# A 129th weight column for the inner norm's mean, squares on ScalarE, and 21 plain scatters in a sorted two-expert layer

## The diff under test

W2 and b2 get a 129th column that holds minus the mean of their row (ScalarE, 16 copies with an accumulator ahead of round one, one for b2), so that the second layer's matmuls yield minus the mean of the output beside it. In round one rows carry 129 columns through the VectorE sums, and sorted rows are 393 instead of 392 words. In round two the inner norm's `bn_stats` and `bn_aggr` on VectorE are gone; ScalarE makes the sum of squares with a Square that has an accumulator. The factor C goes into gamma, beta and eps. Whole tiles are 21 instead of 13. Spins ahead of round one are 25 instead of 16, and the orders of TensorE, ScalarE and VectorE in the rounds are new.

```diff
-    WHOLE = (3, 4, 7, 8, 10, 13, 16, 17, 18, 19, 20, 21, 22)
+    WHOLE = (0, 1, 3, 4, 5, 6, 7, 8, 9, 10, 11, 12, 14, 15, 16, 17, 18, 19, 20, 21, 22,)
+    CM = C + 1
+    MID = CM
+    MEAN = MID + C
+    X1 = MEAN + 1
+    AT = X1 + C
...
+                if q == 2:
+                    act.wait_ge(s_b2, 16)
+                    a.activation(b2_used[:], b2_rows[:, 0:C], ACT.Copy, scale=-1.0 / C,
+                                 accum_out=b2_rows[:, C:CM]).then_inc(s_b2m, 1)
...
+            def square(s):
+                act.wait_ge(s_res, s + 1)
+                a.activation(xin[:, s % NT, :], rows3[:, s, MID:MEAN], ACT.Square, bias=rows3[:, s, MEAN:X1],
+                             accum_out=mv2[:, s, 0, 1:2]).then_inc(s_sq2, 1)
...
-            a.activation(psGamma, gamma[:], ACT.Copy).then_inc(s_affine, 1)
-            a.activation(psBeta, beta[:], ACT.Copy).then_inc(s_affine, 1)
+            a.activation(psGamma, gamma[:], ACT.Copy, scale=float(C)).then_inc(s_affine, 1)
+            a.activation(psBeta, beta[:], ACT.Copy, scale=ROOT_C).then_inc(s_affine, 1)
+            act.wait_ge(s_w2, 16)
+            for k in range(E * HC):
+                ins = a.activation(xin[:, k, :], w2_all[:, k, 0:C], ACT.Copy, scale=-1.0 / C, accum_out=w2_all[:, k, C:CM])
+            ins.then_inc(s_w2m, 1)
             act.preload_act_table(ACT.Sqrt)
             tile_pipeline([(1.11, xT_copy), (2.55, relu)])
-            tile_pipeline([(3.08, lambda s: xT_copy(SLOT_TILES + s)), (4.4, lambda s: relu(SLOT_TILES + s)),
-                           (7.01, deviation, SLOT_TILES + BEHIND),
-                           (9.88, shifted_x1), (9.64, outer)])
+            tile_pipeline([(3.01, lambda s: xT_copy(SLOT_TILES + s)), (4.62, lambda s: relu(SLOT_TILES + s)),
+                           (6.54, square), (6.65, deviation, SLOT_TILES + BEHIND),
+                           (9.83, shifted_x1), (9.71, outer)])
...
-                    t.matmul(psE[n % 2][:, 0:C], hT[:, n % 3, j * P:(j + 1) * P],
-                             w2f[:, bass.ds(e * (HC * C) + j * C, C)], start=(j == 0), stop=False)
+                    t.matmul(psE[n % 2][:, 0:CM], hT[:, n % 3, j * P:(j + 1) * P],
+                             w2f[:, bass.ds(e * (HC * CM) + j * CM, CM)], start=(j == 0), stop=False)
...
-            keep_clock_up(16)
-            pe.wait_ge(s_w2, 16)
+            keep_clock_up(25)
+            pe.wait_ge(s_w2m, 1)
...
-            tile_pipeline([(0.55, turn), (1.86, hidden), (3.47, lambda s: second(s, first_expert[s]))])
+            tile_pipeline([(-1.8, turn), (-0.9, hidden), (0.5, lambda s: second(s, first_expert[s]))])
             keep_clock_up(28)
-            tile_pipeline([(3.72, lambda s: turn(SLOT_TILES + s)), (5.12, lambda s: hidden(SLOT_TILES + s)),
-                           (6.64, lambda s: second(SLOT_TILES + s, second_expert[s]))])
...
+            turn2(0)
+            turn2(1)
+            hidden2(0)
+            hidden2(1)
+            second2(0)
+            turn2(2)
+            second2(1)
+            tile_pipeline([(5.36, lambda s: turn2(s + 3), SLOT_TILES - 3),
+                           (5.54, lambda s: hidden2(s + 2), SLOT_TILES - 2),
+                           (7.36, lambda s: second2(s + 2), SLOT_TILES - 2)])
...
-                v.scalar_tensor_tensor(low(s), mid(s), mv2[:, s, 0, 0:1], psGamma, ALU.subtract,
+                v.scalar_tensor_tensor(low(s), mid(s), rows3[:, s, MEAN:X1], psGamma, ALU.add,
                                        ALU.mult).then_inc(s_tg, 1)
...
-            tile_pipeline([(4.81, add_choice), (4.99, lambda s: stats2(0, s)), (5.68, lambda s: moments2(0, s)),
-                           (5.91, times_gamma), (6.11, rstd2, SLOT_TILES + BEHIND), (6.46, inner),
-                           (7.15, lambda s: stats2(1, s)), (7.79, lambda s: moments2(1, s)),
-                           (8.43, outer_shift), (8.98, outer_sum)])
+            tile_pipeline([(5.52, add_choice), (6.65, times_gamma), (6.94, rstd2, SLOT_TILES + BEHIND),
+                           (7.32, inner), (7.63, stats2), (8.02, moments2),
+                           (9.24, outer_shift), (10.11, outer_sum)])
```

More of the change, by code:

```diff
@@ L111, in build_program @@
     NO_TILE = E * BIN_TILES
-    AT = 3 * C
+    CM = C + 1
[3 more added lines that the diff above has]
+    AT = X1 + C
+    ROOT_C = C ** 0.5
     SLOTS = (NO_TILE + 1) * P
     ROW1 = C + AUX
-    ROW2 = 2 * C + ROW1
+    ROW2 = X1 + ROW1
     STAGED_EARLY = 10
@@ L159, in build_program @@
         b1_rows = sb("b1_rows", [E * HC, P])
[L160 to L163, removed]
+        w2_all = sb("w2_all", [P, E * HC, CM])
+        b2_rows = sb("b2_rows", [E, CM])
+        b2_used = sb("b2_used", [E, C])
+        b2_part = sb("b2_part", [E, 3, CM], BF16)
+        b2_split = sb("b2_split", [3, E * CM], BF16)
         gamma = sb("gamma", [P, C])
@@ L247, in build_program @@
         hT = sb("hT", [P, 3, H])
-        st2 = sb("st2", [P, 2, SLOT_TILES, 6])
+        st2 = sb("st2", [P, SLOT_TILES, 6])
         mv2 = sb("mv2", [P, SLOT_TILES + BEHIND, 2, 2])
@@ L252, in build_program @@
         shift = sb("shift", [P, SLOT_TILES])
-        ln_eps = sb("ln_eps", [P, 1])
+        ln_eps = sb("ln_eps", [P, 2])
         s_w1d = sem("w1_staged")
@@ L267, in build_program @@
         s_b2s = sem("b2_parts")
+        s_b2m = sem("b2_means")
+        s_w2m = sem("w2_means")
         s_b2r = sem("b2_part_rows")
@@ L346, in build_program @@
         s_res = sem("residual_sum")
-        s_st2 = [sem("inner_stats"), sem("outer_stats")]
-        s_mv2 = [sem("inner_moments"), sem("outer_moments")]
+        s_sq2 = sem("inner_squares")
+        s_st2 = sem("outer_stats")
+        s_mv2 = sem("outer_moments")
         s_sd = sem("deviations")
@@ L379, in build_program @@
         psE = [bank[5], bank[6]]
-        filler = (fill[:, 2 * C:], fill[:])
+        filler = (fill[:, X1:], fill[:])
         sorted_rows = (sorted1, sorted2)
@@ L435, in _ @@
             sp.dma_start(gb[:], gate_b[None, :].to_broadcast([P, E])).then_inc(s_gate, 16)
-            sp.dma_start(b2_rows[:], b2).then_inc(s_b2, 16)
+            sp.dma_start(b2_rows[:, 0:C], b2).then_inc(s_b2, 16)
             for q in range(2, NQ):
@@ L440, in _ @@
             sp.dma_start(w1_all[:, :, 0:H], w1.rearrange("e c h -> c e h")).then_inc(s_w1, 16)
-            sp.dma_start(w2_all[:], w2.rearrange("e (j p) d -> p (e j) d", p=P)).then_inc(s_w2, 16)
+            sp.dma_start(w2_all[:, :, 0:C], w2.rearrange("e (j p) d -> p (e j) d", p=P)).then_inc(s_w2, 16)
             sp.dma_start(gamma[:], ln_gamma[None, :].to_broadcast([P, C])).then_inc(s_norm, 16)
@@ L473, in _ @@
                 tile = values(mybir.EngineType.SP, tid[0:1, 0, s:s + 1], NO_TILE)
-                load_row(0, s, tile[0], rows2[:, s, 2 * C:], s_in2)
+                load_row(0, s, tile[0], rows2[:, s, X1:], s_in2)
             fill_tails(1, slice(0, E))
@@ L497, in _ @@
             g.memset(sum_kv[:, :, 0:1], 0.0).then_inc(s_const, 1)
-            g.memset(ln_eps[:], LN_EPS).then_inc(s_const, 1)
+            g.memset(ln_eps[:, 0:1], LN_EPS)
+            g.memset(ln_eps[:, 1:2], C * LN_EPS).then_inc(s_const, 1)
             g.memset(ones_b[:], 1.0).then_inc(s_const, 1)
@@ L542, in split_b2 @@
             def split_b2():
-                pool.wait_ge(s_b2, 16)
+                pool.wait_ge(s_b2m, 1)
                 g.tensor_copy(b2_part[:, 0, :], b2_rows[:]).then_inc(s_b2s, 1)
@@ L746, in relu @@
                 ins.then_inc(s_h, 1)
+            def square(s):
+                act.wait_ge(s_res, s + 1)
+                a.activation(xin[:, s % NT, :], rows3[:, s, MID:MEAN], ACT.Square, bias=rows3[:, s, MEAN:X1],
+                             accum_out=mv2[:, s, 0, 1:2]).then_inc(s_sq2, 1)
             def deviation(i):
                 if i < SLOT_TILES:
-                    act.wait_ge(s_mv2[0], i + 1)
+                    act.wait_ge(s_sq2, i + 1)
                 if i >= BEHIND:
-                    act.wait_ge(s_mv2[1], i - BEHIND + 1)
-                a.activation(sd[:, i, norms_of(i)], mv2[:, i, norms_of(i), 1], ACT.Sqrt, bias=ln_eps[:, 0:1]).then_inc(s_sd, 1)
+                    act.wait_ge(s_mv2, i - BEHIND + 1)
+                a.activation(sd[:, i, norms_of(i)], mv2[:, i, norms_of(i), 1], ACT.Sqrt, bias=ln_eps[:, 1:2]).then_inc(s_sd, 1)
             def shifted_x1(s):
@@ L757, in shifted_x1 @@
                     act.wait_ge(s_shift, s + 1)
-                    a.activation(rows3[:, s, 2 * C:3 * C], rows3[:, s, 2 * C:3 * C], ACT.Identity,
+                    a.activation(rows3[:, s, X1:AT], rows3[:, s, X1:AT], ACT.Identity,
                                  bias=shift[:, s:s + 1]).then_inc(s_xsh, 1)
@@ L763, in outer @@
                     act.wait_ge(s_shift, s + 1)
-                    a.activation(rows3[:, s, 0:C], rows3[:, s, C:2 * C], ACT.Identity, bias=shift[:, s:s + 1],
```

(52 more changed lines are left out.)

## The program it belongs to

```python
x = x + _layernorm(attn(_layernorm(x)))          # this sum is x1
# ffn on xs = _layernorm(x1):  D = 128, E = 8, H = 256, ALPHA = 0.5
def expert(e, v): return relu(v @ W1[e] + b1[e]) @ W2[e] + b2[e]
o0 = expert(top1, xs)
o1 = expert(top2, xs + ALPHA * o0)
r  = xs + g0 * o0 + g1 * o1
mu, var = r.mean(), square(r - mu).mean()
ffn = (r - mu) * rsqrt(var + 1e-5) * gamma + beta        # inner norm
out = x1 + _layernorm(ffn)                               # outer norm
```

## The kernel as it stood

| what | before |
|---|---|
| time, median of 3 | 165.37 us |
| the profiled execution | 165.5 us, its span 163.7 us |
| busy over the span: PE, DVE, ACT, POOL | 134.6, 128.9, 94.4, 96.4 us |
| round one, 77 to 110 us | first second-layer bias matmul of a tile at 81.04 us |
| round two: first transpose's copy on ACT, last of the chain's VectorE pieces | 116.49 us, 141.84 us |
| round two, 130 to 140 us, busy of 10 us: PE, DVE, ACT, POOL | 10.00, 10.00, 8.84, 7.89 us |
| round two: third transpose on PE (behind the load of its rows), first tile's second layer | 118.37 us, 119.16 us |
| last ScalarE table load ahead of round one, first copy of round one | 69.64 us (takes 1.28), 77.26 us |
| BATCH_NORM_STATS2 of round two | 275 ns mean, two per tile |
| spins ahead of round one | 15 matmuls in 5.09 us from 70.01 us |
| first transpose of round one | 76.89 us, PE idle 1.79 us before it |

### Profiler output for the unedited kernel

The page is one execution under the profiler, slowest core; times in us unless marked ns, Lnnn a source line. Parts: engine busy times, 40 slices in busy tenths (PEclk is TensorE's granted clock), DMA queues, the critical chain, the costliest instruction groups (busy, mean ns, idle before and its releaser), DMA issues.

```text
span 163.7 us, 3439 instructions
## 1 busy us (share of the span) xinstructions
PE 134.6 (82%) x773; PEld 91.5 (56%) x778; DVE 128.9 (79%) x529; ACT 94.4 (58%) x325; POOL 96.4 (59%) x115
## 2 busy tenths in 40 slices
PE   0899999897799789384999999999699999998000
PEld 0444554453454665231988888874388878786000
DVE  0676999999999486857489977846559999999950
ACT  3398835674546466130467676630278998998430
POOL 7577236446088776770067777773000878787874
PEclk9999999999858956969699999999999999999955
DMA  4699000020202133432345779710899723132400
GB/s 130 150 345 246 2 2 0 4 64 0 64 19 61 54 102 121 142 96 68 82 136 184 222 240 349 276 47 0 240 364 370 188 25 37 32 42 26 48 20 14
DMA packets 20548, 18.88 MB, mean 115 GB/s; under 512 B 3579, under 2 KB 18884, under 8 KB 20528
## 3 DMA queue, kind: packets, MB, share of 16 engines
q1 hardware_dynamic: 15392, 12.86, 25.9%
q0 software_dynamic: 3840, 5.39, 12.8%
q10 hardware_dynamic: 1296, 0.41, 1.0%
HBM read 9.78 MB, written 10.72 MB: 125 GB/s over the span
## 4 chain that ended last, share of the span: by engine, by line
issue 19%; POOL 16%; DVE 9%; PE 8%; DMA 6%; SPq 1%; ACT 0%; DVEq 0%; POOLq 0%
POOL sorted L589 8%; POOL o L598 4%; DMA rows<-sorted 3%; PE bank L943 3%; DMA sorted<-rows 3%; POOL o L602 3%; PE bank L956 2%; POOL sorted L578 2%; PE bank L935 2%; DVE st L1250 1%; DVE rows L1259 1%; DVE mv L1254 1%; DVE rows L1245 1%; SPq L467 1%; DVE rows L1281 1%
## 5 line engine op out<-in xcount | busy, mean ns | idle before, releaser
L796 PE MATMUL bank<-spin,ones_b 128*128 128x512 bf16 (+1 forms) x101 | 29.6, 444 | 3.8 <-DVE tid L1191 3.2
L589 POOL DMA_INDIRECT sorted<-rows x23 | 22.5, 980 | 16.7 <-DVE rows L1207 9.5
L744 ACT ACTIVATE hT<-bank,w1s 128x128 f32<-128x128 f32 x92 | 28.6, 363 | 5.7 <-PE bank L943 5.6
L956 PE MATMUL bank<-w_all,hT 128*128 x184 | 30.2, 288 | 0.4 <-ACT hT L744 0.4
L943 PE MATMUL bank<-xT,w1s 128*128 128x128 f32 x184 | 29.8, 286 | 0.2 <-ACT xT L737 0.2
L943 PEld LDWEIGHTS bank<-xT,w1s 128*128 128x128 f32 x184 | 26.8, 207 | 1.3 <-ACT xT L737 0.7
L602 POOL DMA_INDIRECT o<-rows x10 | 15.9, 1587 | 16.8 <-ACT rows L764 14.7
L956 PEld LDWEIGHTS bank<-w_all,hT 128*128 128x128 f32 x184 | 24.6, 194 | 1.5 <-issue 0.7
L737 ACT ACTIVATE xT<-bank 128x128 f32<-128x128 f32 x46 | 12.4, 269 | 21.2 <-PE bank L935 21.2
L578 POOL DMA_INDIRECT sorted<-rows x16 | 16.7, 1045 | 9.4 <-DVE rows L1168 5.4
L796 PEld LDWEIGHTS bank<-spin,ones_b 128*128 128x128 bf16 x106 | 12.1, 118 | 17.7 <-issue 10.3
(11 more groups left out here) (150 smaller groups left out, 249.7 us busy)
## 6 DMA issues: line engine op xcount, KB each, us to landing
rows<-sorted SPq DMA_DIRECT2D x23, 196.0 KB, 3.9
sorted<-fill SPq DMA_DIRECT2D x9, 196.0 KB
rows<-sorted SPq DMA_DIRECT2D x23, 68.0 KB, 2.1
xin<-in_L_attn_x SPq DMA_DIRECT2D x4, 256.0 KB, 4.5
w_all<-in_L_ffn_W SPq DMA_DIRECT2D x1, 1024.0 KB, 7.2
o<-rows SPq DMA_DIRECT2D x4, 256.0 KB
sorted<-rows POOLq DMA_INDIRECT x39
o<-rows POOLq DMA_INDIRECT x23
```

The lines of the kernel that those rows point to most:

```text
L589: g.indirect_dma_start(sorted2, bass.IndirectOffsetOnAxis(ap=rows2[:, s, at:at + 1].bitcast(I32), axis=0), rows2[:, s, :], None, bounds_ch ...
L744: ins = a.activation(hT[:, n % 3, j * P:(j + 1) * P], psH[n % 2][:, j * P:(j + 1) * P], ACT.Relu, bias=w1s[:, n % SLOT_TILES, H + j:H + j ...
L796: t.matmul(bank[b][:, 0:width], ones_b[:], spin[:, 0:width], start=True, stop=True)
L956: t.matmul(psE[n % 2][:, 0:C], hT[:, n % 3, j * P:(j + 1) * P], w2f[:, bass.ds(e * (HC * C) + j * C, C)], start=(j == 0), stop=False)
```

## Forecast, written ahead of the run

The prediction took TensorE to pace round one and VectorE round two, with ScalarE the new pace there after the change. Gains of 0.7 + 1.4 + 0.8 = 2.9 us, less 0.3 kept back, gave 162.8 us, range 160.6 to 165.4.

## Timing with the edit

The edit cost 3.1% of the run time.

The changed kernel took 170.24 us (median of 4 runs, 169.05 to 171.5), the kernel before 165.27 us on the same chip: a ratio of 1.0314, with a 95% interval of 1.021 to 1.0419. Ratios are of fast runs alone: a few executions more than 1.5% above the fastest of their kernel are left out of them. The profiled execution of the changed kernel has a span of 169.3 us, 5.6 us more than before; at 171.15 us it was one of the two longer of the four.

A forecast was written before the change was run, and what follows sets the result against it.

The forecast's parts named there:

- the head of round one: Before the first transpose: nine extra spins fill 1.8 us idle, first groups run fast, 1.4 us gained; ScalarE's sixteen copies fit.
- Spins as a gain of 1.4 us: Head of round one: with nine more spins, three groups on the path run at 0.61 us instead of 1.06.
- The head of round two: First tiles' layers no longer queue behind the third transpose, which waited for its load until 118.37: 0.8 us gained.
- The pace of round two: ScalarE, at about 1.54 us per tile, becomes the pace above VectorE's 1.35; only 0.7 us is gained.
- the forecast 1.35 for VectorE: Round two: VectorE falls from 1.57 to about 1.35 us per tile without one statistics and one aggregation.
- 0.7 us forecast: Round two: of the 5 us VectorE sheds, only 23 x 0.03 us is gained, since ScalarE becomes the pace.
- the claim that VectorE alone paced round two before the change: Round two before the change: paced by VectorE, busy for all of 130 to 140 us, 1.57 us per tile.
- The rival named in the prediction: Round two: ScalarE waits on VectorE each tile, 1.75 us, 4 us more over 23 tiles, about 167.3 us; slower given 0.12.
- the terms 0.7, 1.4 and 0.8 us: Forecast gains: round two's pace 0.7 us, head of round one 1.4 us, head of round two 0.8 us.

## Afterwards

### Why the prediction was wrong

The forecast was 162.8 us and faster; measured were 170.24 us and slower, 3.1% above the kernel before. **The cause is TensorE's program at the head of round one**, in two parts of like size: a wait put ahead of the loads of its expert numbers, and a new order of its instructions. With the wait moved behind the loads and the old order back, and all the rest of the change in place, the ratio fell from 1.0314 to 1.0023 and round one from 45.1 us to 39.4.

**The step that failed is the head of round one.** It was put as: nine extra spins fill TensorE's idle 1.8 us before the first transpose, the first groups run fast, and that gives 1.4 us; the sixteen copies on ScalarE, which make the 129th column, fit into its idle time. The copies did fit: ScalarE was done with them at 74.5 us and had its table by 75.8. What wasn't read is what stands behind the wait for them. On TensorE the change puts that wait ahead of two loads of 23 expert numbers each into its registers, which take some 4.5 us (an estimate from the gap from 74.5 to 79.0) and which no row lists as busy. Before the change the wait there was for W2 itself, which had arrived before 69.71 us (ScalarE of the changed kernel reads it from then on), and the loads ran beside the spins. After it they began at 74.5 us, and the first transpose came at 79.0 instead of 76.9 us, behind 3.7 us of idle time in which the clock fell. Moving that one line behind the loads made round one 3.1 us shorter in the traces and took the ratio to the kernel before from 1.0314 to 1.0201. With 16 spins instead of 25 and the wait left in place the transpose stayed at 79.3 us.

**The second part was passed over altogether:** TensorE's new order in round one has no term in the forecast. It puts the first hidden layer ahead of the second transpose, so that at the head TensorE waits for ScalarE twice, 0.37 us each, and the clock stays low for longer; in mid-round a tile takes 1.355 instead of 1.31 us. With the wait moved and this order put back as well, round one took 39.4 us against 42.0, the low clock ended at about 81.6 instead of 84.5 us, and the ratio fell from 1.0201 to 1.0023. By the single traces the wait is worth more (3.1 us against 2.6), by the ratios the order (1.8% against 1.1%); the order put back with the wait left in place wasn't run, so the shares aren't settled. The 129 columns themselves cost no measurable time: they were in that run too, and tiles were 1.31 us apart.

**Spins as a gain of 1.4 us:** right as a mechanism in one execution, not as an expectation. Its premise, that nine more spins fill the idle 1.8 us, failed by itself. The 15 listed before the change took 5.09 us with the clock low from about 70.8 to 74.2 us, and the 24 after it 5.34 us at full clock: only 0.25 us more, and with the wait moved away a gap of 1.6 us was still there. The kernel before with 25 spins for 16 had the first layers' groups at full clock from the first in its profile and a round one 1.07 us shorter, yet over all runs its ratio was 1.0034 (interval 0.9989 to 1.008). The same 24 listed spins lasted 5.34, 7.03 and 7.99 us in executions of three kernels (the changed one, the kernel before with 25 spins, and the one with both orders put back), with the clock at its lower level for none, 3.4 and 5.4 us of them; only the middle one ended just when the first rows were ready. The Trainium skill, page "TensorE: Matmul & The Clock Gate", section "What's actually happening", says that how many matmuls of one kernel run at the low clock differs from run to run; these traces agree as far as different kernels with the same spins can.

**The head of round two:** forecast as 0.8 us gained, since the first tiles' layers no longer queue behind the third transpose. That held for the first tile alone: its bias matmul stood 2.85 us behind the round's first transpose, and 3.41 us before the change. The two tiles behind it lost more, and in all the new order cost 1.7 us against the old one. ScalarE's order was not laid beside TensorE's: ScalarE copies tile 2 before it does the relus of tile 1, and TensorE now transposed tile 2 only behind the second layer of tile 0. The relus of tile 1 waited 1.6 us for that. With the old order at this head the stretch of round two fell from 49.63 to 47.89 us.

**The pace of round two:** right on the engine and the number. ScalarE was forecast at 1.54 us per tile and as the new limit; it took 1.52, and output scatters stood 1.53 apart in mid-round. With the Square left out they stood 1.43 apart, so the forecast 1.35 for VectorE was too low or another engine stood above it. The gain was mis-sized: 0.7 us forecast, and 1.8 us measured, 49.67 before against 47.89 us with the two orders put back. The step behind the size is the claim that VectorE alone paced round two before the change. GpSimd had no room either, and the chain of work that ended last is GpSimd's alone from 142.56 us to its end (start us, us, what):

```profile
142.00 0.50 ACT rows L764
142.56 0.64 issue
143.20 0.78 POOL o L598
...
161.09 0.98 POOL o L598
```

Its timeline in the kernel before:

```profile
134.83 1.57 POOL L602 DMA_INDIRECT o<-rows  x1 [0.30 <-ACT rows L764]
136.70 1.57 POOL L602 DMA_INDIRECT o<-rows  x1 [0.30 <-DVE rows L1281]
138.57 1.02 POOL L598 DMA_INDIRECT o<-rows  x1 [0.30 <-DVE rows L1281]
139.90 1.00 POOL L598 DMA_INDIRECT o<-rows  x1 [0.31 <-issue]
```

From the first output scatter to the last, 34.6 us, the idle time before each but the first was 0.30 or 0.31 us, the least seen in any run, whatever it waited for; an adding scatter took 1.87 us with it, a plain one 1.3. With 21 plain scatters the same stretch takes 32.4 us both in the changed kernel and with the two orders back, and the idle time in mid-round is 0.56 us: GpSimd has room again. One scatter of the changed kernel:

```profile
143.34 0.98 POOL L608 DMA_INDIRECT o<-rows  x1 [0.56 <-issue]
```

So the 1.8 us are 2.2 us less between the output scatters, of which 0.4 us is given back ahead of the first. How much is due to the plain scatters and how much to VectorE's shorter work wasn't tried apart. In the kernel as changed, this 1.8 us gain and the 1.7 us lost at the head cancel, so that round two looks untouched.

The rival named in the prediction, ScalarE at 1.75 us per tile through waits for VectorE, with 167.3 us, came nearer in time but by a mechanism that no trace shows: ScalarE ran at 1.52 us.

In sum, by the single traces: 3.1 us (the wait) + 2.6 us (the order of round one) + 0.2 us (rest of round one) = 5.9 us, less 0.1 us each before round one and in round two, is the 5.7 us by which the last scatter came later.

With the wait moved and TensorE's orders of both rounds put back, the rest of the change took 163.8 us (161.88 to 164.77), near the 162.8 forecast for the whole. That is partly luck: of the terms 0.7, 1.4 and 0.8 us none came out as sized.

### What to carry to other kernels

A wait is not placed by when it is met alone, but by what stands behind it in its engine's order. Here the loads of expert numbers showed in no row, ran beside 24 listed spins when no wait stood ahead of them, and came onto the path when one did, with the first transpose 2.1 us later; so put a wait right before the first instruction that needs its data. The orders of two engines that hand work to each other have to be laid side by side for the first three tiles, not only in the steady state. And equal time in a stretch can be a gain and a loss that cancel: put one part back at a time.

### What the hardware showed that was not expected

- Loading 23 small integers from a table into an engine's registers took about 2.5 us on VectorE (2.49 us unlisted between its instructions) and 46 of them about 4.5 us on TensorE (from the end of the wait ahead of them to the first transpose), so about 0.1 us each, an estimate from these gaps.
- The low clock outlived its gap by much: after a gap of 3.7 us it lasted from 78.1 to 88.3 us; after a gap of 1.6 us it lasted 7 us with one order of the same matmuls and 3.5 us with the other, in one trace of each.
- A plain scatter was listed at 0.98 us on GpSimd with the Square in place and at 1.13 us without it, at the same size; what lengthened it was not tried. With its least idle time of 0.30 us a plain scatter thus took 1.28 us, one that adds 1.85 to 2 us.
